# The first layer norm's residual sums on GpSimd, and the row scatters behind the masked keys

## The edit

The two additions `y = att + x_res` of the first layer norm, which VectorE made ahead of the moments, are made by GpSimd, which starts them as soon as the two divisions are done; VectorE then waits for the second addition ahead of its moments. GpSimd's scatter of a batch's rows moves from the end of the cross slot into the next self slot, behind the additions, the inverse deviation and the masked keys. The last two batches' scatters stay where they were.

```diff
             def first_norm(b):
-                dve.wait_ge(res_in.sem, res_in.count(b))
-                dve.wait_ge(ln[SELF].sem, ln[SELF].count(b, 4))
-                for t in range(T2):
-                    nc.vector.tensor_tensor(y[:, t, :], att[:, t, :], x_res[:, t, :], ALU.add).then_inc(ln[SELF].sem, 1)
+
                 mean_and_variance(SELF, b, 6, y, stats)
...
+            def residual_sum(b):
+
+                pool.wait_ge(res_in.sem, res_in.count(b))
+                pool.wait_ge(ln[SELF].sem, ln[SELF].count(b, 4))
+                ready()
+                for t in range(T2):
+                    nc.gpsimd.tensor_tensor(y[:, t, :], att[:, t, :], x_res[:, t, :], ALU.add).then_inc(ln[SELF].sem, 1)
...
             def emit(i, X, Y, bX, bY):
                 if X == SELF:
                     if there(bX - 1):
+                        residual_sum(bX - 1)
                         inverse_deviation(SELF, bX - 1)
                     if there(bY + 1):
                         masked_keys(bY + 1)
+                    if there(i - 4) and i - 4 < NB - 2:
+                        scatter(i - 4)
                 else:
...
                     if there(i - 3):
                         place(i - 3)
-                        scatter(i - 3)
+                        if i - 3 >= NB - 2:
+                            scatter(i - 3)
```

## The computation

```python
x = _layernorm(x + _L0_attn_ref(x, wq, wk, wv))
x = _layernorm(x + _L0_xattn_ref(x, ctx, ctx, mask, Wq, bq, Wk, bk, Wv, bv, Wo, bo))
x = _layernorm(x + _L0_ffn_ref(x, router_w, router_b, w1, b1, w2, b2))
```

## Where the time went without the edit

| | |
|---|---|
| time, median of 3 runs (lowest to highest) | 2438.73 us (2432.7 to 2441.23) |
| the profiled execution: time, span | 2440.19 us, 2438.4 us |
| its mean granted TensorE clock | 0.925 of full speed |
| TensorE busy | 2259.4 us (93%) |
| VectorE busy | 1202.3 us (49%) |
| ScalarE busy | 1004.5 us (41%) |
| GpSimd busy | 600.8 us (25%) |

### Its profile

The page is one execution under the profiler, slowest core; times in us unless marked ns, Lnnn a source line. Parts: engine busy times, 40 slices in busy tenths (PEclk is TensorE's granted clock), DMA queues, the critical chain, the costliest instruction groups (busy, mean ns, idle before and its releaser), DMA issues. The chain is left out here.

```text
span 2438.4 us, 48599 instructions
## 1 busy us (share of the span) xinstructions
PE 2259.4 (93%) x18843; PEld 1557.1 (64%) x18846; DVE 1202.3 (49%) x2522; ACT 1004.5 (41%) x1538; POOL 600.8 (25%) x937
## 2 busy tenths in 40 slices
PE   8999999899999999999999899998979999999991
PEld 4566666666666656666666666666548778777871
DVE  3566666655666656666666665666311111111114
ACT  2354454444445444455444454444321222222125
POOL 2112223222222322222222222222222122112214
PEclk7899999989999998999999999999789999999995
DMA  6101001101100010000000100000012333333217
GB/s 208 60 24 32 28 29 50 63 27 41 45 28 25 30 33 26 21 25 22 21 21 29 30 22 24 22 22 20 18 40 31 74 79 81 74 76 68 31 17 284
DMA packets 97666, 115.72 MB, mean 47 GB/s; under 512 B 12096, under 2 KB 91021, under 8 KB 95392
## 3 DMA queue, kind: packets, MB, share of 16 engines
q1 hardware_dynamic: 68112, 82.38, 10.5%
q0 software_dynamic: 17664, 18.35, 4.7%
q10 hardware_dynamic: 11664, 11.88, 1.6%
HBM read 64.53 MB, written 56.05 MB: 49 GB/s over the span
## 5 line engine op out<-in xcount | busy, mean ns | idle before, releaser
L867 DVE TENSOR_REDUCE smax<-ps_s 128x4 f32<-128x1024 f32 x500 | 610.4, 1221 | 478.4 <-PE ps_s L574 295.1
L753 ACT ACTIVATE prob<-ps_e 128x1024 f32<-128x1024 f32 x500 | 511.4, 1023 | 636.8 <-PE ps_e L583 487.8
L574 PE MATMUL ps_s<-stack 17*128 17x256 f32 x4000 | 612.4, 426 | 102.2 <-DVE smax L867 92.5
L583 PE MATMUL ps_e<-stack 18*128 18x256 f32 x4000 | 608.3, 424 | 2.9 <-ACT prob L753 1.9
L574 PEld LDWEIGHTS ps_s<-stack 17*128 17x128 f32 x4000 | 367.2, 197 | 297.5 <-DVE smax L867 159.9
L583 PEld LDWEIGHTS ps_e<-stack 18*128 18x128 f32 x4000 | 363.5, 196 | 7.5 <-DMA stack<-nrows 2.9
L1534 ACT ACTIVATE hid<-m_ps_h,b_sb 128x320 f32<-128x320 f32 x256 | 134.9, 527 | 415.3 <-PE m_ps_h L1494 414.2
L1494 PE MATMUL m_ps_h<-m_cols,w_sb 128*128 128x320 f32 x1024 | 292.8, 435 | 0.6 <-DVE m_cols L1551 0.6
L1511 PE MATMUL m_ps_o<-w_sb,hid 128*128 128x256 f32 x1280 | 278.9, 379 | 0.0
L599 PE MATMUL ps_w<-prob,val 128*32 128x256 f32 x4096 | 276.5, 416 | 1.7 <-ACT prob L753 1.7
L1511 PEld LDWEIGHTS m_ps_o<-w_sb,hid 128*128 128x128 f32 x1280 | 243.2, 190 | 34.8
(11 more groups left out here) (134 smaller groups left out, 2360.1 us busy)
## 6 DMA issues: line engine op xcount, KB each, us to landing
w_sb<-in_w SPq DMA_DIRECT2D x16, 1024.0 KB, 6.3
slot_rows_dram<-fill ACTq DMA_DIRECT2D x8, 1290.0 KB, 9.9
m_rows<-slot_rows_dram SPq DMA_DIRECT2D x16, 645.0 KB, 4.9
xT<-in_xT SPq DMA_DIRECT2D x32, 256.0 KB, 2.8
ctxT<-in_ctxT SPq DMA_DIRECT2D x32, 256.0 KB, 2.8
x_res<-in_x SPq DMA_DIRECT2D x32, 256.0 KB, 2.7
stack<-nrows SPq DMA_DIRECT2D x512, 2.0 KB
sums_dram<-x SPq DMA_DIRECT2D x32, 256.0 KB
```

The costliest lines, as they stand in the source:

```text
L574: mm = nc.tensor.matmul(scores[:, p % 2, t, :], stack[X][rows, Q, p // HG, t * P:(t + 1) * P], stack[X][rows, K, p // HG, :], start=True, ...
L583: mm = nc.tensor.matmul(shifted[:, p % 2, t, :], stack[Y][rows, K, h // HG, t * P:(t + 1) * P], stack[Y][rows, Q, h // HG, :], start=True, ...
L753: nc.scalar.activation(prob[:, h:h + 2, :].rearrange("p h s -> p (h s)"), shifted[:, :, :, :].rearrange("p h t s -> p (h t s)"), ACT.Exp, ...
L867: nc.vector.tensor_reduce(max_columns(X, p), scores[:, :, :, :], AX.X, ALU.max)\
```

## A guess before measuring

The path was taken to run through TensorE, idle 3.03 us per batch, then at half clock. 7.25 us less 2.1 for routing left 5.2 us, 145 us over about 28 steps; three quarters, 110 us, gave 2330 us (2285 to 2446).

## Measured

Faster: a run takes 6.8% less time than it did.

The changed kernel took 2273.09 us (median of 8 runs, 2269.64 to 2279.48) against 2438.82 us (8 runs, 2432.7 to 2449.18): a ratio of 0.932, with a 95% interval of 0.9302 to 0.9337. That is 165.7 us less; 2330 us, 108.7 us less, had been forecast, and the time lies 12 us under the range. The profiled execution has a span of 2274.5 us and a mean granted TensorE clock of 0.963, against 0.925 before.

What follows compares the result with a forecast made beforehand.

Steps and rivals of the forecast that it cites:

- the range: Whole kernel: forecast time between 2285 and 2446 us, around 2330 us.
- the sums would earn little by themselves: VectorE: the 0.75 us of residual sums leaving it are not the main term, since it mostly waits for TensorE.
- the hole belongs to the scatters and to where they stand: TensorE's 3.03 us idle per batch lies at the end of four scatters, which the change moves some 15 us later.
- The rival that was named: Idle time only moves with the scatters, and GpSimd's slower sums delay the second projection: 2450 us; slower given 0.22.
- the routing was counted as the steps' own cost: Late steps: transposing and routing finished rows, 53.9 us in 26 steps, taken as 2.1 us each and deducted.
- The sum: Per step, 7.25 us less 2.1 leaves 5.2 us; over about 28 steps 145 us, three quarters counted, 110 us.
- the gap of 7.25 us: Self-slot third maxima from step to step: 54.68 us late, less 47.43 us in early steps before any scatter.
- a quarter was held back for the new place: Scatters behind the masked keys may still cost something, so three quarters of 145 us, 110 us, was counted.
- the two steps that were read: Late self slots in the trace: third maximum waits 3.3 us on something remote, step taken as 54.68 us.

## Review

### Why the prediction was right in its cause and wrong in its size

**The main cause.** The gain of 165.7 us comes, but for a few us at most that the sums may add, from the new place of the scatters. While GpSimd issues its four indirect DMAs of a batch, and up to 1.3 us longer, some of TensorE's semaphore signals reach the other engines late, by up to 3.6 us. With the scatters at the end of the cross slot this hit the signal of the third duo's scores in the self slot behind it: VectorE began its maxima only after 3.25 us of idling, TensorE stood idle for 3.0 us (the hole), and it then got only 1.2 GHz for up to 10.2 us. With the scatters moved alone the kernel took 2283.0 us, 0.933 of the time before; with the sums moved alone 2444.6 us, 0.9994 of it; with the scatters left out 2257.6 us. With plain DMAs in the scatters' old place it took 2273.0 us, and no signal of TensorE came more than 0.09 us late.

**Right: the sums would earn little by themselves.** VectorE's 0.75 us of additions a step were said to be no main term, because VectorE mostly waits for TensorE. Moved alone they gave nothing that can be measured; beside the moved scatters the steps are 0.28 us shorter in the traces (47.69 against 47.97 us), about 8 us in all, which the times do not tell from nothing (0.932 and 0.933). GpSimd's two additions take 1.41 us beside VectorE's third maximum, and VectorE then waits 0.27 us for them in some steps and not in others. The page "SBUF — State Buffer" of the Trainium skill (SBUF: two separate sides) says that a VectorE operation with two SBUF inputs and a GpSimd operation that reads SBUF lock each other out of a shared port. By that rule the sums on VectorE could have made a hole if they had run beside the scatters; in the trace before they start at 914.90 us, behind the hole and 2.4 us behind the last scatter, and with the sums moved alone the hole stayed at 3 us, so here they did not.

**Right, and in part by luck: the hole belongs to the scatters and to where they stand.** The rival that was named, that the hole belongs to the scatters wherever they stand and would only move with them, is not what the change did, but it is what happened in another place: ahead of the masked keys the scatters cost as much as at the end of the cross slot (2443.6 us, a ratio of 1.0). There the late signal was that of the transposes which feed the next projection (2.5 us late). Behind the masked keys the late signals are those of the routing (1.9 us late, read in the next slot), of the next batch's key transposes (1.2 us) and of the eighth duo's scores (0.7 us, with 1.89 us of products for the values behind it in TensorE's queue). The prediction gave no reason why the new place would be a good one, so that it was one is luck; it would have had to list what signals TensorE gives in the 6 us behind the first scatter, and which of them TensorE itself needs back soon.

**Wrong: the routing was counted as the steps' own cost.** The sum took 2.1 us a step off the gap of 7.25 us between early steps (47.43 us) and late ones (54.68 us), for transposing and routing the finished rows, which early steps lack. With the scatters left out, the steps with this work take 47.43 us, as the early ones without it: its matmuls fall into time in which TensorE was idle. The term should have been zero. This is the step that failed; it is worth 2.1 us in each of 28 steps, 59 us.

**Wrong, and smaller: a quarter was held back for the new place.** A cost of a quarter of the gain, 35 us, was put on the scatters behind the masked keys. Between the kernel without scatters and the changed one there are 0.2 us a step, 6 us in all; but the changed one has its sums on GpSimd. With the sums on VectorE in both, the scatters behind the masked keys cost 0.5 us a step (47.97 against 47.46 us), 14 us in all.

**Wrong the other way: the two steps that were read were long ones.** The step of 54.68 us that the sum started from is not the mean, which is 53.62 us: after the hole the clock stayed low for 10.2, 6.8 or 3.4 us, and the long kind was read. By luck this took back part of the two errors, 1.1 us a step, 30 us. With the mean, without the deduction for the routing and without the quarter, the sum is 53.62 less 47.43, 6.19 us in 28 steps: 173 us, where 165.7 us were measured.

**The clock.** Of the 5.9 us a step, more comes from the clock (3.66 us, estimated as half of the time at 1.2 GHz) than from the idle time itself (2.60 us). The sum had both in it, since it went by the length of the steps. The page "TensorE: Matmul & The Clock Gate" of the Trainium skill (Part 1: The HAM clock gate) says that the clock falls to half after idle time; the trace agrees, with a granted clock of 0.53 in the 10.5 us behind the hole and 0.98 in the 7.3 us that hold it.

### What to carry to other kernels

A wait that the profile puts down to something remote, and that ends with the issue of GpSimd's indirect DMAs, is worth a run without them: here 3 us of waiting cost 6 us a step, by the idle time and the clock behind it, and only the place of the DMAs had to change. When such a DMA is moved, look at what TensorE signals in the microseconds behind it and who must answer before TensorE goes on; a place 5 us earlier gave the whole gain back. And a difference between two kinds of steps is not to be cut by the busy time of the work that one of them has more, unless that work is shown to lengthen the step.

### What the runs showed of the hardware

GpSimd's indirect DMA of 128 rows of 1,032 bytes (about 1.0 us of GpSimd each, four in a row over 5 us) delays some of TensorE's semaphore signals, by up to 3.6 us and until up to 1.3 us behind the last one; ScalarE's and VectorE's own signals in the hole that was looked at came within 0.02 us of their instructions' ends. A plain DMA of 128 such rows from the same queue (0.57 us each) does not do it: no signal was more than 0.09 us late. In the attention half's last steps, where VectorE has no more maxima to take, scatters ran beside TensorE's signals that came on time (1760.05 us to 1760.08), so it is not every signal beside every scatter; what decides was not found.
